# Joining feature groups in twos with seven block products instead of eight, in an fp32 interaction layer on TensorE

### What does this kernel compute?

```python
# x: (512, 64) f32, W: (43744, 512) f32, b, gamma, beta: (512,)
pairs = combinations(range(64), 2); trips = combinations(range(64), 3)
pw = x[:, pairs[:, 0]] * x[:, pairs[:, 1]]
tp = x[:, trips[:, 0]] * x[:, trips[:, 1]] * x[:, trips[:, 2]]
h = concatenate([x, pw, tp], axis=1) @ W + b
mu, var = mean(h, -1), var(h, -1)
return relu((h - mu) * rsqrt(var + 1e-5) * gamma + beta)
```

### What was edited?

Sixteen pairs of groups (i, k) are joined. Their products over c chunks of two tiles each (2c tiles of P, halved by batch and by the tile's place in the chunk) and the drained sums form a block product with two rows and two columns of blocks, done by a Winograd form of Strassen's scheme: seven block products P1 to P7 in place of eight. The sums on the side of P (four arrays per chunk, `sums`) are made once, by GpSimd, and split like P. The sums on the side of W (T1 to T4 of each pair) are made in place in `w_raw` by GpSimd. A block product takes 2 batch tiles x c tiles x 3 matmuls. c is 2 for four pairs, 3 for three, 4 for three and 5 for six. Tiles of a group beyond 2c (up to ten) run plainly as "E" units in the same banks; nine short groups before the pairs and the tiles beyond the tenth after them stay plain. Fourteen drains of VectorE end a pair. A split of W takes up to two tiles in one instruction.

Multiplications of gathered features (left x right) move from VectorE to GpSimd, their hi part from VectorE to ScalarE. P's chunks are read back from DRAM. The features of the packed tiles go to places of `a_hi`/`a_lo` that are free after the pairs, sixteen of them, and are built from 20 units before the pairs' own last tiles on. The loads of the packed rows of W and the gathers of P move from the GpSimd queue to the SyncE queue. The whole program is unrolled.

```diff
+CHUNKS = 5
+RAW = 23
+RING = 8
+A_SLOT = {"P1": 0, "P2": 2, "P3": 7, "P4": 3, "P5": 4, "P6": 5, "P7": 6}
+BANK = {"P1": 0, "P6": 0, "P7": 0, "P5": 2, "P3": 2, "P2": 4, "P4": 6}
+SOURCE = {"P1": "B11", "P5": "B12", "P2": "B21", "P6": "B12", "P3": "B22", "P7": "B11", "P4": "B12"}
+BY = {"T1": "POOL", "T2": "POOL", "T3": "POOL", "T4": "POOL"}
...
+HEAD = list(range(GROUPS - 1, 30, -1))
+JOINED = [(26, 30), (25, 29), (24, 28), (20, 27), (19, 23), (18, 22), (13, 17), (12, 16), (14, 21), (11, 15),
+          (10, 9), (8, 7), (6, 5), (4, 3), (2, 1), (0, -1)]
+LATE = list(range(9, -1, -1))
+CAP = 2 * CHUNKS
...
+for _q, (_i, _k) in enumerate(JOINED):
+    _c = min(CHUNKS, tiles_of(_k) // 2)
+    _extra = min(tiles_of(_i), CAP) - 2 * _c
...
+    for _what in ("P1", "P5", "P2", "P6", "P3", "P7", "E", "P4"):
...
+    for _what, _of, _to, _other, _lo in (("T1", "P5", "B12", "B11", None), ("T2", "P6", "B12", "B22", "P5"),
+                                         ("T3", "P7", "B11", "B12", "P1"), ("T4", "P4", "B12", "B21", "P6")):
...
+def pack_at(n):
+    return FINAL_FIRST - 20 + (n * 3) // 2 if n < 16 else PACK_FIRST + n - 6
...
+GATHER = 4
+PRODS = 3
+ACT_LEAD = 2
...
         def _(pool):
...
+            def sums_of(c):
+                n = S_ORDER.index(c)
+                pool.wait_ge(chunk_in, 16 * chunk_number(c))
+                if n:
+                    pool.wait_ge(a_ready, BUILT["S", S_ORDER[n - 1]])
+                a11, a21, a12, a22 = (chunk[:, k, :] for k in range(4))
+                nc.gpsimd.tensor_tensor(sums[:, 0, :], a21, a22, ALU.add).then_inc(s_ready, 1)
+                nc.gpsimd.tensor_tensor(sums[:, 2, :], a11, a21, ALU.subtract).then_inc(s_ready, 1)
+                pool.wait_ge(s_ready, 4 * n + 1)
+                nc.gpsimd.tensor_tensor(sums[:, 1, :], sums[:, 0, :], a11, ALU.subtract).then_inc(s_ready, 1)
+                pool.wait_ge(s_ready, 4 * n + 3)
+                nc.gpsimd.tensor_tensor(sums[:, 3, :], a12, sums[:, 1, :], ALU.subtract).then_inc(s_ready, 1)
+
+            def add(n):
+
+                at = ADDS[n]
+                for k in at.loads:
+                    pool.wait_ge(w_landed[LOADS[k].kind], landed(k))
+                if at.lo:
+                    pool.wait_ge(lo_ready, at.lo)
+                if at.after:
+                    pool.wait_ge(t_ready[at.after[0]], at.after[1])
+                to = w_raw[:, at.raw:at.raw + at.width, :]
+                other = w_raw[:, at.other:at.other + at.width, :]
+                first, second = (to, other) if at.what == "T1" else (other, to)
+                nc.gpsimd.tensor_tensor(to, first, second, ALU.subtract).then_inc(t_ready["POOL"], 1)
...
         def _(dve):
...
+            def split_lo(u):
+                unit = UNITS[u]
+                rows = rows_of_pack(unit.pack) if unit.what == "pack" else P
+                dve.wait_ge(hi_ready, u + 1)
+                nc.vector.tensor_tensor(w_lo[0:rows, unit.ring:unit.ring + unit.width, :],
+                                        w_raw[0:rows, unit.raw:unit.raw + unit.width, :],
+                                        w_hi[0:rows, unit.ring:unit.ring + unit.width, :].bitcast(F32),
                                         ALU.subtract).then_inc(lo_ready, 1)
...
+            def drain(n):
+                at = DRAINS[n]
+                dve.wait_ge(w_used, at.unit + 1)
+                if ACC_LAST[at.m]:
+                    dve.wait_ge(drained, ACC_LAST[at.m])
+                nc.vector.scalar_tensor_tensor(
+                    out=acc[:, at.m, :], in0=psum[:, at.bank, :], scalar=scale[:, at.m, at.column:at.column + 1],
+                    in1=acc[:, at.m, :], op0=ALU.mult, op1=ALU.add).then_inc(drained, 1)
+                ACC_LAST[at.m] = n + 1
+
+            done = 0
+            for u, unit in enumerate(UNITS):
+                for kind, n in BUILDS_BEFORE.get(u, []):
+                    build_lo(kind, n)
+                split_lo(u)
...
+                while done < len(DRAINS) and DRAINS[done].unit + DRAIN_LEAD <= u:
+                    drain(done)
+                    done += 1
...
         def _(pe):
...
+            for u, unit in enumerate(UNITS[:N_UNITS - LAST]):
+                pe.wait_ge(lo_ready, u + 1)
+                if built_for(unit) > built:
+                    built = built_for(unit)
+                    pe.wait_ge(a_ready, built)
+                if unit.bank_free:
+                    pe.wait_ge(drained, unit.bank_free)
...
+                    for k in range(unit.width):
+                        c = unit.chunk - 1 - k
+                        for m in range(2):
+                            bank = unit.banks[m]
+                            cols = slice(m * P, (m + 1) * P)
+                            last = three(bank, a_hi[:, c, s, cols], a_lo[:, c, s, cols], unit.ring + k,
+                                         bank not in begun, False)
+                            begun.add(bank)
+                last.then_inc(w_used, 1)
+DRAIN_LEAD = 2
+ADD_LEAD = 2
```

More of the change, by code:

```diff
@@ L99, in pair_runs @@
     return out
[L102 to L114, removed]
+SELECTED = 2
 def selections():
@@ L126, in selections @@
     return sel
+CHUNKS = 5
[4 more added lines that the diff above has]
+SOURCE = {"P1": "B11", "P5": "B12", "P2": "B21", "P6": "B12", "P3": "B22", "P7": "B11", "P4": "B12"}
+OPENS = ("P1", "P5", "P2")
+ONE = D
+BY = {"T1": "POOL", "T2": "POOL", "T3": "POOL", "T4": "POOL"}
+@dataclass
+class Load:
+    kind: str
+    first: int
+    slots: tuple
+    group: int = 0
+    e: int = 0
+    n: int = 0
+    chunks: int = 0
+    pack: int = -1
+    count: int = 0
+    after_lo: int = 0
+    after_t: int = 0
@@ new lines @@
+@dataclass
+class Unit:
+    what: str
+    load: int
+    raw: int
+    width: int
+    ring: int = 0
+    chunk: int = 0
+    tiles: tuple = ()
+    pack: int = -1
+    banks: tuple = ()
+    opens: bool = False
+    by: str = ""
+    t: int = 0
+    ring_free: int = 0
+    bank_free: int = 0
+@dataclass
+class Drain:
+    unit: int
+    bank: int
+    m: int
+    column: int
+@dataclass
+class Add:
+    what: str
+    pair: int
+    raw: int
+    other: int
+    width: int
+    by: str
+    lo: int = 0
+    after: tuple = ()
+    unit: int = 0
+    loads: tuple = ()
@@ new lines, in add_load, with add_unit @@
+def add_load(kind, slots, **what):
+    KIND_COUNT[kind] = KIND_COUNT.get(kind, 0) + 1
+    LOADS.append(Load(kind, len(UNITS), tuple(slots), count=KIND_COUNT[kind],
+                      after_lo=max(_slot_lo[s] for s in slots), after_t=max(_slot_t[s] for s in slots), **what))
+    return len(LOADS) - 1
+def add_unit(what, load, raw, width, **more):
+    at = _ring_at[0]
+    if at + width > RING:
+        at = 0
+    users = [u for u in _ring_user[at:at + width] if u is not None]
+    unit = Unit(what, load, raw, width, ring=at, ring_free=max(users, default=-1) + 1, **more)
+    unit.bank_free = max(_bank_drain[b] for b in unit.banks) if unit.opens else 0
+    for s in range(at, at + width):
+        _ring_user[s] = len(UNITS)
+    _ring_at[0] = (at + width) % RING
+    UNITS.append(unit)
+    return len(UNITS) - 1
@@ new lines, in add_drain, with widths, plain_group @@
+def add_drain(unit, bank, m, column):
+    DRAINS.append(Drain(unit, bank, m, column))
+    _bank_drain[bank] = len(DRAINS)
+def widths(n):
+    return [(k, min(2, n - k)) for k in range(0, n, 2)]
+def plain_group(number, i, lo, hi, slots):
+    n = hi - lo + 1
+    load = add_load(f"G{number % 4}", slots, group=i, e=hi, n=n)
+    first = 4 * (number % 2)
+    banks = tuple(range(first, first + BT))
+    for k in range(n):
+        u = add_unit("tile", load, slots[n - 1 - k], 1, tiles=(lo + k,), banks=banks, opens=k == 0)
+    for s in slots:
+        _slot_lo[s] = u + 1
+    return u, first, i
@@ new lines @@
+PAIR_END = LATE_CHUNK = len(UNITS)
+_at = 0
+for _n, _i in enumerate(LATE):
+    _t = tiles_of(_i) - CAP
+    if not _t:
+        continue
+    if _at + _t > RINGS:
+        _at = 0
+    _u, _first, _ = plain_group(len(HEAD) + _n, _i, CAP + 1, tiles_of(_i), list(range(_at, _at + _t)))
+    _at += _t
+    for _m in range(BT):
+        add_drain(_u, _first + _m, _m, _i)
+FINAL_FIRST = len(UNITS)
+FINAL_BANK = 4 - _first
+_t = PT - CAP
+if _at + _t > RINGS:
+    _at = 0
+_slots = list(range(_at, _at + _t))
@@ new lines @@
+_final_load = add_load("G0", _slots, group=-1, e=PT, n=_t)
+for _n in range(_t):
+    _u = add_unit("tile", _final_load, _slots[_t - 1 - _n], 1, tiles=(CAP + 1 + _n,),
+                  banks=tuple(range(FINAL_BANK, FINAL_BANK + BT)), opens=_n == 0)
+for _s in _slots:
+    _slot_lo[_s] = _u + 1
+_at += _t
+PACK_FIRST = len(UNITS)
+for _n in range(PACKS):
+    _at %= RINGS
+    _load0 = add_load(f"K{_n % 8}", [_at], pack=_n)
+    _u = add_unit("pack", _load0, _at, 1, pack=_n, banks=tuple(range(FINAL_BANK, FINAL_BANK + BT)))
+    _slot_lo[_at] = _u + 1
+    _at += 1
@@ new lines, with landed @@
+N_UNITS = len(UNITS)
+FIRST_SUMS = len(DRAINS)
+PACK_COUNT = {}
```

(161 more changed lines are left out.)

522 lines of the change are left out of this document (339 added, 183 removed).

### What did one profiled run look like?

One profiled execution on the slowest core, in us unless ns is written; L12 is line 12 of the kernel. 1 busy time (PEld: TensorE's weight loads), 2 busy tenths in 40 slices (PEclk: granted clock), 3 DMA queues, 4 the chain that ended last, 5 costly groups with the idle time before them and its releaser, 6 DMA issues.

```text
span 1021.1 us, 13533 instructions
## 1 busy us (share of the span) xinstructions
PE 959.2 (94%) x4112; PEld 783.8 (77%) x4112; DVE 438.0 (43%) x698; ACT 216.6 (21%) x354; POOL 116.0 (11%) x229
## 2 busy tenths in 40 slices
PE   8999999999999999999999999999999994696876
PEld 5788888888888888888888888888888773574655
DVE  3765544444334334343432343243243422444776
ACT  2222222222222222222222222222221200210121
POOL 5310110101001001010100010000000803203000
PEclk9999999999999999999999999999999997797987
DMA  5544434324223224343322342243141724625441
GB/s 170 167 142 134 138 139 143 106 90 171 90 92 124 93 103 134 114 144 124 130 62 87 133 162 68 77 175 116 40 175 39 207 68 125 166 76 147 152 134 42
DMA packets 62523, 122.39 MB, mean 120 GB/s; under 512 B 7569, under 2 KB 7569, under 8 KB 62490
## 3 DMA queue, kind: packets, MB, share of 16 engines
q1 hardware_dynamic: 45901, 90.71, 26.7%
q0 software_dynamic: 10368, 21.38, 7.2%
q10 hardware_dynamic: 6221, 9.90, 3.0%
HBM read 116.72 MB, written 5.24 MB: 119 GB/s over the span
## 4 chain that ended last, share of the span: by engine, by line
PE 79%; DMA 12%; DVE 4%; SPq 3%; issue 1%; ACT 0%; ACTq 0%; DVEq 0%
PE psum L500 26%; PE psum L501 26%; PE psum L502 26%; DMA right<-p_list 7%; DMA left<-x_t 5%; SPq L259 3%; DVE prod L389 1%; DVE w_lo L372 1%; PE psum L489 1%; DVE acc L410 0%; DVE p_hi L394 0%; DMA right<-sel 0%; ACT w_hi L306 0%; ACTq L333 0%; DVE p_lo L396 0%
## 5 line engine op out<-in xcount | busy, mean ns | idle before, releaser
L500 PE MATMUL psum<-w_hi,p_hi 128*128 (+1 forms) x1368 | 541.7, 396 | 50.3 <-DVE w_lo L372 26.3
L501 PE MATMUL psum<-w_lo,p_hi 128*128 (+1 forms) x1368 | 538.7, 394 | 0.0
L502 PE MATMUL psum<-w_hi,p_lo 128*128 (+1 forms) x1368 | 538.3, 393 | 0.0
L372 DVE TENSOR_TENSOR w_lo<-w_raw,w_hi (+1 forms) x342 | 230.2, 689 | 395.6 <-ACT w_hi L306 395.4
L306 ACT CAST w_hi<-w_raw (+2 forms) x342 | 209.6, 620 | 770.0 <-PE psum L502 581.8
L500 PEld LDWEIGHTS psum<-w_hi,p_hi 128*128 128x128 f32 x1368 | 261.1, 191 | 113.1 <-DVE w_lo L372 28.1
L502 PEld LDWEIGHTS psum<-w_hi,p_lo 128*128 128x128 f32 x1368 | 260.7, 191 | 55.1
L501 PEld LDWEIGHTS psum<-w_lo,p_hi 128*128 128x128 f32 x1368 | 261.2, 191 | 53.9
L410 DVE SCALAR_TENSOR_TENSOR acc<-psum,x_col,acc 128x512 f32<-128x512 f32 x156 | 106.2, 744 | 83.9 <-PE psum L502 83.9
L284 POOL DMA_DIRECT2D p_list<-prod x16 | 8.9, 555 | 710.1 <-DVE prod L389 710.1
L389 DVE TENSOR_TENSOR prod<-left,right 128x512 f32<-128x512 f32 (+1 forms) x50 | 34.3, 686 | 85.1 <-DMA right<-p_list 52.6
(11 more groups left out here) (23 smaller groups left out, 20.4 us busy)
## 6 DMA issues: line engine op xcount, KB each, us to landing
w_raw<-w SPq DMA_DIRECT2D x3, 3072.0 KB, 11.9
w_raw<-w SPq DMA_DIRECT2D x2, 3584.0 KB, 13.4
w_raw<-w SPq DMA_DIRECT2D x3, 2304.0 KB, 9.2
w_raw<-w SPq DMA_DIRECT2D x2, 3328.0 KB, 13.0
w_raw<-w SPq DMA_DIRECT2D x3, 2048.0 KB, 9.2
w_raw<-w SPq DMA_DIRECT2D x2, 2816.0 KB, 12.1
w_raw<-w SPq DMA_DIRECT2D x3, 1792.0 KB, 7.7
w_raw<-w SPq DMA_DIRECT2D x2, 2560.0 KB, 11.4
```

The costliest lines, as they stand in the source:

```text
L372: nc.vector.tensor_tensor(w_lo[0:rows, k % RING, :], raw, w_hi[0:rows, k % RING, :].bitcast(F32), ALU.subtract).then_inc(lo_ready, 1)
L500: nc.tensor.matmul(psum[:, bank + m, :], hi[:, cols], wh, start=start, stop=False)
L501: nc.tensor.matmul(psum[:, bank + m, :], hi[:, cols], wl, start=False, stop=False)
L502: last = nc.tensor.matmul(psum[:, bank + m, :], lo[:, cols], wh, start=False, stop=stop)
```

### How fast was the old version?

| | before |
|---|---|
| median of three runs | 1022.5 us (1021.89 to 1024.48) |
| span of the profiled execution | 1021.1 us |
| PE busy (matmuls) | 959.2 us, 94% (4112) |
| DVE busy | 438.0 us, 43% |
| ACT busy | 216.6 us, 21% |
| POOL busy | 116.0 us, 11% |
| DMA | 122.39 MB, mean 120 GB/s |

### What happened to the run time?

The edit cost 4.9% of the run time.

The changed kernel takes 1073.2 us (median of four, 1072.8 to 1076.1) against 1022.5 us for the kernel before (median of three): a ratio of 1.049 (95% interval 1.047 to 1.052). A fourth run of the kernel before, in a slower state, took 1105.5 us and does not count here. The change makes the kernel 51 us slower, with 354 matmuls fewer.

A forecast was written before the change was run, and what follows sets the result against it. The prediction took TensorE to bound the kernel before, by its count of matmuls. It summed 1022 - 80 (fewer matmuls) - 45 (end) + 20 (sums and waits) = 917 us, 8 in 10 between 880 and 975.

The forecast's parts named there:

- What held: Sixteen joined pairs: 354 of 4,104 matmuls fall away at 0.226 us each, 80 us, all on the path.
- the first 50 us hold 163 matmuls, 13 us short, and stay so: Start of the kernel: the first 50 us were to keep their 163 matmuls, 13 us short, unchanged.
- I give back about 45 us: End, from 850 us on: of 67 us lost waiting for packed features, sixteen tiles built ahead return about 45.
- I charge 20 us: Added time for GpSimd's sums, which were to hide beside the matmuls, and for ring and bank waits: 20 us.
- about 630 us of busy time: Whole kernel: VectorE, with added splits (122 us) and drains (107 us), busy about 630 of 900 us, below TensorE.
- The pairs of two chunks: Among the tightest places for VectorE: about 20 us of its work to 24 us of TensorE's.
- The rival: Each GpSimd sum shuts VectorE out, a five-chunk pair needs 61 us against 54, features slip: 1,050 us, chance 10%.

### Why was the prediction wrong?

The prediction was 917 us (880 to 975) and faster; the kernel took 1073 us, 5% slower.

**The main cause.** The change puts the small DMAs that gather features, and those that load W's packed rows, into SyncE's in-order program, ahead of what the matmuls wait for. Two runs show the price. With each gathered feature of P in two DMAs instead of five to twelve pieces the kernel took 28 us less (1044.9 us). With the 96 piece loads of W's packed rows back on GpSimd it took 23 us less (1050.2 us). GpSimd's sums of W come third: with them cut to 8 of 512 columns it took 36 us less (1037.6 us). These are 87 of the 131 us that the changed kernel loses beyond the kernel before; the three were not run together.

**What held.** The change takes 354 matmuls away (3758 for 4112), and at 0.226 us each that is 80 us. In the run with the sums cut, the packed tiles' DMAs merged, W's loads early and the first chunks free of the features, the stage from 200 to 700 us held 2199 matmuls, one every 0.227 us, so the seven products can run at full rate. As built the gain was lost again: a time is what its matmuls need plus what TensorE stands still or runs slowly, and that second part grew by 71 us in the first 200 us, by 25 between 200 and 700 and by 35 after 700.

**The step that failed: "the first 50 us hold 163 matmuls, 13 us short, and stay so."** In the kernel after they held 58, and the first 200 us held 513 instead of 825: 71 us, the largest loss of any stage. I had read the diff's new order for W's sums and never put a time to the order of SyncE's program. Before, SyncE issued little but W's loads in this stage. Now 40 small gather DMAs (25 us) stood ahead of the third load of W, which went out at 37 us, and the read-back of P's chunks stood behind them too. ScalarE in turn makes P's hi parts and W's in one order, so a late chunk stops W's splits. With the two DMAs to a feature (same bytes and order, another P) W's third load went out at 16 us and the first 200 us held 621 matmuls. W's loads moved ahead of the gathers brought nothing (1076.7 us), as ScalarE then waited 37 us for a chunk; chunks that need no features brought about nothing either (1069.4 us), both together 13 us (1060.2 us). Moving the gathers back to GpSimd made it 1087.6 us: they then stood ahead of W's sums there, and ScalarE waited up to 16.7 us for one. So it isn't SyncE's queue as such, but small DMAs in line ahead of what the matmuls wait for, on either of the two engines tried.

Of the 71 us, the pieces account for 24 (108 matmuls) and the sums for 11 (47 matmuls), each by a run of its own. The other 36 were not isolated. In every run ScalarE waited 20 us for the first pair's loads of W, whose places in `w_raw` come free with the last short group, and with two DMAs to a feature it still waited 34 us for chunks of P and their sums; that these are the rest is only argued.

**The second step that failed: "I give back about 45 us" at the end.** The end lost 111 us instead of 76, 35 more, so this term was 80 us off. Sixteen packed tiles were to be built ahead, but the gathers that feed them are pieces in ScalarE's and SyncE's lines, and SyncE had W's 96 packed pieces added. At one point it issued 37 of them for 46 us while GpSimd waited 43 us for a factor. Putting these loads back on GpSimd took the end's loss from 111 to 91 us; the other 15 of the 35 us were not isolated. With the left factor, the right factor and the rows of W of each packed tile in one DMA each, the kernel took 975.4 us, 98 us less, and the end lost 13 us; the 76 us before show that most of this was there all along. Building ahead moves work, and the supply had been the limit.

**The term that was too small: "I charge 20 us" for GpSimd's sums, the ring and the banks.** Between 200 and 700 us TensorE lost 25 us, and the sums alone cost 36 us in all, 11 of them in the start. I had put VectorE at about 630 us of busy time; it was 748. The two-tile splits alone took 343 us, and 213 us with the sums cut, which is 130 us that I had not counted. The pairs of two chunks, which I had put at 24 us of matmuls, have 96 of them (22 us) in three cases and 120 (27 us) in one. The three terms are all of the miss: 71 + 80 + 5 = 156 us, from 917 to 1073.

**The rival.** I gave 10% to a time of 1,050 us, by GpSimd's sums shutting VectorE out. The exclusion is real: VectorE's two-tile splits took 1.99 us beside the sums and 1.23 us with the sums cut, while the drains took 0.741 us, as before (0.744). The Trainium skill, page SBUF — State Buffer, section Who interferes with whom, says that a VectorE instruction with two SBUF inputs contends with a GpSimd one that reads SBUF, and that one with at most one SBUF input, outside the two-port modes, doesn't; the trace agrees in both. But VectorE had room: even at 461 of 500 us busy, TensorE kept 95% of its rate. The price of the sums, this and their lateness together, is 36 us, not enough by itself to turn 80 us of gain into a loss of 51.

**The sum as it was:** 1022 - 80 + 71 + 25 + 35 = 1073 us.

**What stays open.** The run with the four edits together (W's loads early, three chunks of P without a wait for the features, the sums cut, the packed DMAs merged) took 930.1 us, 9% below the kernel before, and its start still lost 64 us. It doesn't show that seven products for eight pay: nearly all of the sums' work is left out there, and merged DMAs would help the kernel before too. If its end lost 10 us, as in this run, instead of 76, it would take about 1022 - 66 = 956 us; that is an estimate, and no run tried it.

### What carries over to other kernels?

When a change moves DMA issues or makes one engine's program longer, write down for each in-order stream what stands ahead of the transfer that the busiest engine needs next, and put the measured time of one issue to it; a saving in matmuls is paid out only where these streams keep up. If freeing one line of waits changes nothing, look for a second one in the same stretch before you drop the theory. Count small DMAs as work, and compare the loss by stage with matmul counts, not busy time. An experiment that mends what the kernel before has too says what the mending is worth, and not what the change is worth.

### What did the runs show of the hardware?

- GpSimd's fp32 product of two SBUF tiles of 128x512 took 1.25 us at best, against 0.69 us on VectorE, a ratio of 1.8. The Trainium skill, page GPSIMD Engine Reference, section Performance versus the Vector engine, gives 1.96 for 2,048 columns; the trace is near it. A two-tile sum took 2.40 us where it ran fastest and 2.92 us in the mean.
- A piece DMA on SyncE held its queue for 0.42 us in the median and up to 12.2 us (95 gathers of `right` for the packed tiles); merged to one DMA a tile, 36 of them, 0.33 us and at most 1.3 us. The 109 pieces that gather P's features took 0.33 us in the median and up to 5.3 us on SyncE; on GpSimd they took 0.51 us and at most 0.69 us. What the longest wait for was not shown. The merged DMAs changed the rows of a DMA as well as their number, so the runs don't tell the two apart. The Trainium skill, page DMA: Bandwidth & Descriptors, section Why a DMA increments its semaphore by 16 and not by 1, says that a DMA is spread over as many engines, up to 16, as divide its slowest dimension. By that rule, as an estimate, 118 rows would use two and 128 rows sixteen. No run here shows it.
- After TensorE had stood still for 24.8 us, its next matmuls came 0.43 us apart and later ones 0.23 us apart, at 1.2 and 2.4 GHz. Between 50 and 100 us, where it stopped again and again, the granted clock was 0.77 in the mean; in the kernel before it was 1.00. A loss of supply is so paid a second time.
